# A two-layer graph kernel on one core: order of the attention blocks, of the last group's maxima and of the end; h's three parts read in place

## The chip, the cores and the metric

The kernel runs on one core of a Trainium2 chip. The metric is the device time of one execution in microseconds. Engines are called PE (TensorE, with its weight loads as PEld), DVE (VectorE), ACT (ScalarE), POOL (GpSimd) and SP (SyncE, which here only issues transfers).

## The reference

There are N = 4096 nodes with D = 128 features, and `adj` is a 4096 x 4096 int32 matrix of zeros and ones with one entry in 256 set.

```python
h = jnp.maximum(_layernorm(x, axis=-1), 0.0)
# layer 0: for each node the maximum of h over its neighbours, 0 without one
out0 = where(any(adj != 0), max over neighbours j of h[j], 0)
x = x + out0
h = jnp.maximum(_layernorm(x, axis=-1), 0.0)
# layer 1: attention over the neighbours
Wh = h @ W
e = leaky_relu(Wh @ a[:128] + (Wh @ a[128:]).T, 0.2)
attention = softmax(where(adj > 0, e, -9e15), axis=1)
x = x + elu(attention @ Wh)
```

## The kernel before

**Start.** x comes in four chunks of 8 row tiles. DVE takes mean and variance of each chunk. ACT norms chunks 0 to 2 (`relu_x`, L494) and DVE chunk 3 (L1280, L1282), all into `h_sb`, which is a view of `r_all`. Each chunk is stored to DRAM as `h_rows`, so that rows can be fetched from there by index. `split` (L962 to L971, once for each chunk, DVE) writes h as three bf16 numbers whose sum is h exactly, into `h3`: a cast, a difference, a cast, a difference.

**Layer 0, a loop over 32 row tiles t.** ACT turns the tile's adjacency into signs (L472). PE transposes them (`turn_signs`, L695), and ACT evicts the result as an fp8 mask (L479). PE forms running counts (`find_first`, L705), and ACT evicts from them a mask of the first neighbour in each column group of 128 (`first`, L485). PE multiplies `first` with the three parts of h, so that p_G holds the row of that first neighbour (`rows_of_first`, L734: 8 calls a tile, each with 4 column groups by 3 parts = 12 matmuls). DVE folds each result into the running maximum `acc` (`collect`, L979 and L982). All further neighbours are listed by `pack_all`, `pack_first` and DVE's sorting steps; POOL fetches the listed rows with indirect transfers (L424: 8 of the tile's own, L430: up to 8 shared by a group of 4 tiles), and DVE folds them in: `last_own` (L1118 to L1129), and `share` (L1140, 4 instructions for each of 8 shared rows). `finish_group` adds the maxima to x and takes mean and variance again, `scale` makes the factors of the norm, and ACT and PE make of it h2, `r_all`, `lam` and `Whg` for this group of 4 tiles (`turn_h2`, `make_s`, `make_t`, `make_Wh`). The order on PE, ACT and DVE is written out by hand in their three programs, and each engine runs its own strictly in that order.

**Layer 1, four blocks s of 8 row tiles.** DVE makes a weight tile (`weigh`, L1305: 128 x 1024 numbers, 32 for each block, into `WB` = 4 buffers); PE multiplies it with `Whg[:, j]` (`attend`, L851: 8 matmuls in fp32, which the profile shows as 16 instructions). Blocks take turns in the two halves of PSUM (psA, psB). Within block 0 the last two groups of layer 0 are still finished: before weigh 2 (group 6 and the own rows of tile 30), before weigh 9 (own rows of tile 31) and before weigh 12 (all 8 `share` of group 7, `finish_group`, `scale`). After each block DVE runs `divide` (L1312 to L1316), which waits until PE has used all of the block's weights; only then come the weigh steps of the next block. ACT evicts both signs of the block (L627, L631) and takes the exponential (L644), and POOL combines them with x in three tensor operations (L459, L460, L464). The masks `M` are loaded a block ahead.

**End.** After the last block DVE and ACT share the work in halves of 4 tiles, SP stores each half (L351), and then 13 small DVE instructions (L1377 to L1390) judge whether a list ran over; one matmul (L891) and L1392 make `redo`. All engines wait for `redo`, read it and skip a large fallback branch.

## Time and profile before

| what | value |
|---|---|
| median of 3 runs | 728.8 us (728.58 to 731.6) |
| profiled execution | 728.91 us |
| its span, first to last instruction | 727.1 us |
| around the span | 1.8 us |
| granted PE clock, mean | 0.969 |
| busy, PE / DVE / ACT / POOL | 635.6 / 620.0 / 434.2 / 334.7 us |

The busy shares are means over stages with different limits: layer 0 runs to about 448 us, block 0 to 527.7 us, and the other three blocks to 712.5 us. Matmuls are pipelined, so PE's busy time says less than the spacing of its matmuls.

### The profile page before, as it was taken

How to read it: one execution, taken by the hardware profiler on the slowest of the kernel's cores; microseconds unless marked ns; L12 is line 12 of the kernel's file. 1: busy time of each engine (PE TensorE's matmuls, PEld its weight loads, DVE VectorE, ACT ScalarE, POOL GpSimd, SP SyncE). 2: the span in 40 equal slices, each digit the busy share in tenths (PEclk: the TensorE clock that was granted, in tenths of full speed). 3: DMA queues.
4: the chain of work that ended last, by engine and by line, in shares of the span. 5: the costliest groups of instructions: out<-in, count | busy, mean ns of one | idle time of the engine just before them, and what ended most of it. 6: DMA issues, size and time to landing. Idle time of an engine off the chain costs nothing.

```text
span 727.1 us, 21374 instructions
## 1 busy us (share of the span) xinstructions
PE 635.6 (87%) x8679; PEld 573.8 (79%) x8679; DVE 620.0 (85%) x1878; ACT 434.2 (60%) x527; POOL 334.7 (46%) x343
## 2 busy tenths in 40 slices
PE   0599999899999999998999977779989989989992
PEld 0478887787878778787787867779989988988991
DVE  5967989999999999999999999995498769759764
ACT  4889999999899898997998955342020020011001
POOL 5007677677677675776776766400031022005000
PEclk9979999999999999999999996989999999999997
DMA  9857749649568487388496376200231061001001
GB/s 319 296 215 269 279 150 393 239 155 380 191 243 302 176 316 285 115 313 333 139 329 249 115 294 223 79 1 1 78 155 31 1 232 30 2 1 30 1 1 32
DMA packets 35607, 127.07 MB, mean 175 GB/s; under 512 B 6144, under 2 KB 18688, under 8 KB 31408
## 3 DMA queue, kind: packets, MB, share of 16 engines
q1 hardware_dynamic: 23328, 105.52, 38.7%
q0 software_dynamic: 9056, 18.56, 8.4%
q10 hardware_dynamic: 3120, 1.57, 0.7%
q8 instruction: 69, 1.13, 0.6%
q14 instruction: 34, 0.28, 0.1%
HBM read 104.60 MB, written 21.04 MB: 173 GB/s over the span
## 4 chain that ended last, share of the span: by engine, by line
PE 50%; DVE 28%; ACT 11%; issue 6%; DMA 3%; DVEq 1%; ACTq 0%; POOL 0%; POOLq 0%
PE psB L851 13%; PE psA L851 12%; PE psB L734 11%; DVE weights L1305 7%; DVE acc L982 5%; DVE row_max L1140 4%; PE psA L705 4%; ACT arena L485 3%; ACT arena L472 3%; PE psA L695 3%; ACT arena L479 3%; DMA G<-h_rows,idx 2%; PE psB L717 2%; PE psB L722 2%; DVE acc L1121 2%
## 5 line engine op out<-in xcount | busy, mean ns | idle before, releaser
L424 POOL DMA_INDIRECT G<-h_rows,idx x256 | 265.8, 1038 | 141.7 <-issue 110.3
L734 PE MATMUL psB<-h,arena 128*128 128x128 bf16 x3072 | 216.4, 221 | 11.9 <-DVE acc L982 9.9
L1305 DVE SCALAR_TENSOR_TENSOR weights<-r_all,lam,arena 128x1024 f32<-128x1024 f32 x128 | 178.9, 1428 | 38.8 <-PE psA L851 21.4
L734 PEld LDWEIGHTS psB<-h,arena 128*128 128x128 fp8e4 x3072 | 182.0, 99 | 29.1 <-DVE acc L982 20.6
L982 DVE TENSOR_TENSOR acc<-acc,psB 128x512 f32<-128x512 f32 x224 | 152.3, 680 | 22.4 <-PE psB L734 19.9
L485 ACT ACTIVATE arena<-psA 128x1024 fp8e4<-128x1024 f32 x128 | 132.8, 1037 | 10.0 <-PE psA L705 10.0
L851 PE MATMUL psA<-Whg,weights 128*128 128x129 f32 x1024 | 123.2, 284 | 14.2 <-DVE weights L1305 14.2
L851 PEld LDWEIGHTS psA<-Whg,weights 128*128 128x128 f32 x1024 | 121.5, 200 | 16.5 <-issue 14.6
L479 ACT ACTIVATE arena<-psA 128x1024 fp8e4<-128x1024 bf16 x128 | 130.4, 1031 | 5.6 <-PE psA L695 4.1
L851 PE MATMUL psB<-Whg,weights 128*128 128x129 f32 x1024 | 115.6, 275 | 7.0 <-DVE weights L1305 7.0
L851 PEld LDWEIGHTS psB<-Whg,weights 128*128 128x128 f32 x1024 | 114.7, 192 | 7.9 <-issue 5.5
L472 ACT ACTIVATE arena<-arena 128x4096 bf16<-128x4096 int32 x32 | 116.2, 3633 | 0.0
L705 PE MATMUL psA<-arena,prefix_b 128*128 128x512 fp8e4 x256 | 77.8, 386 | 17.5 <-ACT arena L479 7.6
L459 POOL TENSOR_TENSOR h<-h,x_sb 128x1024 f32<-128x1024 f32 x3 | 8.9, 2983 | 167.7 <-ACT h L644 167.7
L695 PEld LDWEIGHTS psA<-ident_b,arena 128*128 128x128 bf16 x1024 | 67.6, 101 | 22.3 <-ACT arena L472 5.5
L695 PE MATMUL psA<-ident_b,arena 128*128 128x128 bf16 x1024 | 81.1, 225 | 4.1 <-ACT arena L472 3.7
L1140 DVE SCALAR_TENSOR_TENSOR row_max<-G,owner,row_max 128x128 f32<-128x128 f32 x256 | 71.7, 343 | 0.0
L627 ACT ACTIVATE h<-psB,neg_rden 128x128 f32<-128x128 f32 x12 | 3.3, 378 | 111.9 <-DVE neg_rden L1316 111.9
L627 ACT ACTIVATE h<-psA,neg_rden 128x128 f32<-128x128 f32 x16 | 4.3, 383 | 76.2 <-DVE neg_rden L1316 76.2
L717 PEld LDWEIGHTS psB<-pack_b,arena 128*128 128x128 fp8e4 x1024 | 35.2, 96 | 8.9
L722 PE MATMUL psB<-pack_b,arena 128*128 128x10 bf16 x1024 | 39.7, 167 | 0.7 <-ACT arena L485 0.7
L705 PEld LDWEIGHTS psA<-arena,prefix_b 128*128 128x128 bf16 x256 | 17.9, 97 | 27.4 <-issue 18.4
(160 smaller groups left out, 598.2 us busy)
## 6 DMA issues: line engine op xcount, KB each, us to landing
arena<-in_adj SPq DMA_DIRECT2D x32, 2048.0 KB
maskT_rows<-arena SPq DMA_DIRECT2D x32, 512.0 KB
arena<-maskT_rows SPq DMA_DIRECT2D x4, 4096.0 KB, 14.3
G<-h_rows,idx POOLq DMA_INDIRECT x256
x_sb<-in_x SPq DMA_DIRECT2D x4, 512.0 KB, 6.3
h_rows<-r_all ACTq DMA_DIRECT2D x3, 512.0 KB, 8.0
out<-h SPq DMA_DIRECT2D x3, 512.0 KB, 3.2
h_rows<-r_all SPq DMA_DIRECT2D x1, 512.0 KB, 4.2
```

What stands on the lines that cost most here:

```text
L424: pool.indirect_dma_start(own_rows[:, b, k, :], None, h_ext, bass.IndirectOffsetOnAxis(ap=idx[:, b, k:k + 1], axis=0), bounds_check=N + P ...
L472: act.activation(sign[:, t % 2], adj_t[:, t % 2], ACT.Sign, accum_out=sign_sum[:, t:t + 1]).then_inc(sign_ready, 1)
L479: act.activation(maskT[:, t % 2, k * TS:(k + 1) * TS, :], p_T[k % 2], ACT.Relu, saturate=False).then_inc(T_copied, 1)
L485: act.activation(first[:, t % 2, k * TS:(k + 1) * TS, :], p_Q, ACT.Relu, saturate=False).then_inc(Q_copied, 1)
L695: last = pe.transpose(p_T[k % 2][:, s * P:(s + 1) * P], sign[:, t % 2, j * P:(j + 1) * P], ident_b[:])
L705: last = pe.matmul(p_Q[:, h * 512:(h + 1) * 512], prefix_b[:], maskT[:, t % 2, j:j + GB, :], start=True, stop=True)
L722: last = pe.matmul(keys_of(j), first[:, t % 2, j, :], pack_b[:, 1, :], start=False, stop=j == T - 1, skip_group_check=True)
L734: last = pe.matmul(p_G[c % 2][:, s * P:(s + 1) * P], first[:, t % 2, j, :], h3[:, j, part, :], start=part == 0, stop=part == 2)
L851: last = pe.matmul(att[s % 2][:, i // 2, i % 2 * D1:(i % 2 + 1) * D1], weights[:, n % WB, i * P:(i + 1) * P], Whg[:, j, :], start=(j == 0 ...
L982: V.tensor_tensor(acc_of(t), acc_of(t), p_G[c % 2], ALU.max).then_inc(first_used, 1)
L1140: V.scalar_tensor_tensor(row_max[:, b, q, :], shared_rows[:, b, k, :], owner[:, b, q, k:k + 1], row_max[:, b, q, :], ALU.mult, ALU.max).th ...
L1305: V.scalar_tensor_tensor(weights[:, n % WB, :].rearrange("p (i r) -> p i r", i=SB), r_all[:, SP_ROWS * s:SP_ROWS * (s + 1)].rearrange("p ( ...
```

## The change

1. **h in place.** `h_sb`, the three parts of h and `elu` move into one buffer `hx`; `left` has a place of its own for all 32 tiles (in `weights`, which is unused in layer 0). Part 0 is the upper 16 bits of each fp32 word of h, part 1 the upper 16 bits of each word of `left`, both read where they stand, with a step of 4 bytes; part 2 is a packed bf16 array. `split` has no casts and two differences.
2. **Start.** ACT norms chunks 0 and 1, DVE chunk 2, POOL chunk 3. PE runs `rows_of_first(0, 2)` and `(0, 3)` before `turn_signs(1, 0)` and no longer in the loop.
3. **Last group.** `last_own(31)` comes before weigh 7; the 8 `share` of group 7 come one each before weigh 10 to 17, `finish_group` before weigh 18, `scale` before weigh 20. On PE `turn_h2(7)` to `make_Wh(7)` move from j = 18 to 21 to j = 22 to 26.
4. **Block changes.** `divide(s - 1)` comes before weigh 3 of block s.
5. **End.** In the last block PE runs the last 4 weight tiles first for row tiles 0 to 3 and then for 4 to 7, and DVE and ACT finish the first half while PE works on the second. The judgement of the lists moves before weigh 8 of block 3; `redo` is made before the last combining instruction; SP waits for its stores after the branch.

```diff
-    LATE = 3
+    LATE = 2
...
-        h3 = sb("h3", [P, T, 3, D], BF16)
+        hx = sb("hx", [P, 6 * SP_ROWS])
...
+        h_sb = hx[:, 0:N].rearrange("p (t d) -> p t d", t=T)
+        left = weights[:].rearrange("p b i -> p (b i)").rearrange("p (t d) -> p t d", t=T)
+        upper = lambda v: v.bitcast(BF16).rearrange("p (t d u) -> p t d u", t=T, u=2)[:, :, :, 1]
+        h3 = (upper(hx[:, 0:N]), upper(weights[:].rearrange("p b i -> p (b i)")),
+              hx[:, N:N + N // 2].bitcast(BF16).rearrange("p (t d) -> p t d", t=T))
...
@@ def _(sp):
-            for h in range(2):
-                sp.wait_ge(out_stored[h], 16 * (NS // 2 + (h == b)))
...
+            all_stored()
...
@@ def _(pool):
+            c = XC - 1
+            pool.wait_ge(shift_ready, XC)
+            for t in range(c * XT, T):
+                last = pool.tensor_scalar(h_sb[:, t, :], x_sb[:, t, :], rstd[:, t:t + 1], shift[:, t:t + 1], ALU.mult, ALU.add)
+            last.then_inc(pool_scaled, 1)
+            pool.wait_ge(pool_scaled, 1)
+            pool.drain()
+            pool.tensor_scalar(h_sb[:, c * XT:T], h_sb[:, c * XT:T], 0.0, None, ALU.max).then_inc(h_late[1], 1)
...
@@ def _(act):
-            relu_x(2)
...
+            for h in range(2):
+                act.wait_ge(half_divisor, h + 1)
+                for i in range(HB * h, HB * h + 2):
+                    last = take_low(s, i)
+                last.then_inc(low_ready, 1)
+                act.wait_ge(high_ready, h + 1)
+                for i in range(HB * h + 2, HB * (h + 1)):
+                    take_low(s, i)
+                act.drain()
+                act.activation(elu[:, b, 0, HB * h:HB * (h + 1)], elu[:, b, 0, HB * h:HB * (h + 1)], ACT.Exp, scale=-1.0).then_inc(half_exp, 1)
...
@@ def rows_of_first(t, c):
-                        last = pe.matmul(p_G[c % 2][:, s * P:(s + 1) * P], first[:, t % 2, j, :], h3[:, j, part, :],
+                        last = pe.matmul(p_G[c % 2][:, s * P:(s + 1) * P], first[:, t % 2, j, :], h3[part][:, j, :],
...
-            for c in range(2):
+            for c in range(4):
                 rows_of_first(0, c)
...
+            for h in range(2):
+                for j in range(T - WB, T):
+                    last = attend(NS - 1, j, HB * h, HB * (h + 1))
+                last.then_inc(half_summed, 1)
...
@@ def split(c):
-                then(V.tensor_copy(h3[:, tiles, 0, :], h_sb[:, tiles]))
-                then(V.tensor_tensor(left, h_sb[:, tiles], h3[:, tiles, 0, :], ALU.subtract))
-                then(V.tensor_copy(h3[:, tiles, 1, :], left))
-                then(V.tensor_tensor(h3[:, tiles, 2, :], left, h3[:, tiles, 1, :], ALU.subtract).then_inc(h3_ready, 1))
+                then(V.tensor_tensor(left[:, tiles], h_sb[:, tiles], h3[0][:, tiles], ALU.subtract))
+                V.tensor_tensor(h3[2][:, tiles], left[:, tiles], h3[1][:, tiles], ALU.subtract).then_inc(h3_ready, 1)
...
@@ def _(dve), block 0
-                if j == 9:
+                if j == 7:
                     last_own(T - 1)
-                if j == 12:
-                    for k in range(SHARED):
-                        share(NG - 1, k)
+                if 10 <= j < 10 + SHARED:
+                    share(NG - 1, j - 10)
+                if j == 10 + SHARED:
                     finish_group(NG - 1)
+                if j == 12 + SHARED:
                     scale(NG - 1)
...
-            divide(0)
             for s in range(1, NS):
...
                 for j in range(T):
+                    if j == WB - 1:
+                        divide(s - 1)
+                    if s == NS - 1 and j == T // 4:
+                        judge_lists()
                     weigh(s, j)
-                divide(s)
...
@@ the last block on DVE
+            for h in range(2):
+                half = slice(HB * h, HB * (h + 1))
+                divide_half(h)
+                for bank in (2 * h + 1, 2 * h):
+                    if bank == 2 * h:
+                        dve.wait_ge(low_ready, h + 1)
+                    for i in range(2 * bank, 2 * bank + 2):
+                        t = SB * s + i
+                        last = V.tensor_scalar(elu[:, b, 1, i, :], att[b][:, bank, i % 2 * D1:i % 2 * D1 + D], rden[:, t:t + 1], 0.0,
+                                               ALU.mult, ALU.max)
+                    if bank > 2 * h:
+                        last.then_inc(high_ready, 1)
+                dve.drain()
+                then(V.tensor_tensor(elu[:, b, 1, half], elu[:, b, 1, half], x_sb[:, SB * s + HB * h:SB * s + HB * (h + 1), :], ALU.add))
                 if h:
+                    dve.wait_ge(lost_sum, 1)
+                    V.tensor_scalar(redo[:], p_lost, 0.5, None, ALU.is_gt).then_inc(redo_known, 1)
+                dve.wait_ge(half_exp, h + 1)
                 V.scalar_tensor_tensor(elu[:, b, 2, half], elu[:, b, 0, half], -1.0, elu[:, b, 1, half],
                                        ALU.add, ALU.add).then_inc(half_out, 1)
```

`divide_half` is `divide` for four row tiles with the tests of the sums' range beside it, and `judge_lists` holds the other 9 small judging instructions.

## Rows read from the trace of the kernel before

**Rows 1.** Windows: length, busy (count) of PE PEld DVE ACT POOL, PEclk, DMA share, GB/s.

```profile
172.34:223.85 51.51, 48.28 (x832) 41.16 (x830) 49.89 (x208) 47.70 (x50) 37.95 (x38) 1.00 0.72 259
...
449.59:482.10 32.51, 28.57 (x214) 27.75 (x214) 30.78 (x75) 15.62 (x39) 11.39 (x11) 0.89 0.28 106
...
486.32:527.70 41.38, 41.38 (x342) 40.73 (x342) 23.99 (x19) 4.47 (x10) 0.00 (x0) 0.94 0.11 40
527.75:588.35 60.60, 57.68 (x512) 57.33 (x512) 46.78 (x36) 5.29 (x17) 9.67 (x3) 1.00 0.22 79
588.35:650.45 62.10, 57.95 (x512) 57.40 (x512) 46.95 (x37) 5.29 (x17) 9.44 (x3) 1.00 0.13 51
650.45:712.51 62.06, 57.95 (x512) 57.40 (x512) 46.94 (x36) 5.29 (x17) 9.40 (x3) 1.00 0.03 10
```

**Rows 2.** Timeline of the start: start us, us, engine, line, tiles, count [idle before].

```profile
18.43 0.17 DVE L959 SCALAR_TENSOR_TENSOR shift<-mv,rstd 128x8 f32<-128x8 f32 x1
...
21.78 3.18 ACT L494 ACTIVATE r_all<-x_sb,shift,rstd 128x128 f32<-128x128 f32 x8
21.93 1.89 PE L695 MATMUL psA<-ident_b,arena 128*128 128x128 bf16 x16 [3.01 <-ACT arena L472]
...
25.41 1.94 ACT L479 ACTIVATE arena<-psA 128x1024 fp8e4<-128x1024 bf16 x2 [0.46 <-ACT r_all L494]
...
34.84 2.72 PE L734 MATMUL psB<-h,arena 128*128 128x128 bf16 x24
...
38.27 1.89 PE L695 MATMUL psA<-ident_b,arena 128*128 128x128 bf16 x16 [0.70 <-ACT arena L472]
38.96 0.69 DVE L979 COPY acc<-psB 128x512 f32<-128x512 f32 x1 [0.26 <-issue]
```

**Rows 3.** Groups of DVE from 0 to 45 us: count | busy, mean ns | idle before.

```profile
L971 DVE TENSOR_TENSOR h<-weights,h 128x1024 bf16<-128x1024 f32 x4 | 4.9, 1226 | 0.3
...
L970 DVE CAST h<-weights 128x1024 bf16<-128x1024 f32 x4 | 2.8, 694 | 0.3
```

**Rows 4.** Chain that ended last, two pieces: start us, us, what.

```profile
96.02 0.69 PE psB L734 x12
...
667.54 44.95 PE psB L851 x400
```

**Rows 5.** Timeline of block 0.

```profile
473.56 8.48 DVE L1140 SCALAR_TENSOR_TENSOR row_max<-G,owner,row_max 128x128 f32<-128x128 f32 x32
...
478.37 3.74 PE L851 MATMUL psA<-Whg,weights 128*128 128x129 f32 x32
...
484.90 4.87 DVE L1305 SCALAR_TENSOR_TENSOR weights<-r_all,lam,arena 128x1024 f32<-128x1024 f32 x4
```

**Rows 6.** Timeline after the change to block 2, and two weigh steps of block 3.

```profile
589.48 17.14 DVE L1305 SCALAR_TENSOR_TENSOR weights<-r_all,lam,arena 128x1024 f32<-128x1024 f32 x9 [0.19 <-issue]
...
590.91 10.96 PE L851 MATMUL psA<-Whg,weights 128*128 128x129 f32 x96 [2.60 <-DVE weights L1305]
...
594.76 2.99 POOL L459 TENSOR_TENSOR h<-h,x_sb 128x1024 f32<-128x1024 f32 x1 [45.03 <-ACT h L644]
...
601.19 3.14 POOL L464 TENSOR_TENSOR h<-h 128x1024 f32<-128x1024 f32 x1
...
680.35 1.28 DVE L1305 SCALAR_TENSOR_TENSOR weights<-r_all,lam,arena 128x1024 f32<-128x1024 f32 x1 [0.50 <-PE psB L851]
...
705.37 1.28 DVE L1305 SCALAR_TENSOR_TENSOR weights<-r_all,lam,arena 128x1024 f32<-128x1024 f32 x1 [0.50 <-PE psB L851]
```

**Rows 7.** Timeline of the end.

```profile
712.51 0.17 DVE L1312 COPY dens<-psB 128x8 f32<-128x8 f32 x1 [5.86 <-PE psB L851]
...
718.18 0.69 DVE L1374 SCALAR_TENSOR_TENSOR h<-h 128x512 f32<-128x512 f32 x1
...
721.68 0.15 DVE L1392 TENSOR_SCALAR redo<-psB 1x1 int32<-1x1 f32 x1 [0.28 <-PE psB L891]
```

**Rows 8.** DMA issues: queue, count, KB each, median us to landing.

```profile
out<-h SPq DMA_DIRECT2D x2, 256.0 KB, 2.3
```

More of the change, by code:

```diff
@@ L212, in gnn_layers @@
         h_ready = sem("h_ready")
-        h_late = sem("h_late")
+        h_late = [sem(f"h_late{c}") for c in range(XC - LATE)]
+        pool_scaled = sem("pool_scaled")
         h_stored = sem("h_stored")
@@ L646, in _ @@
             s, b = NS - 1, (NS - 1) % 2
-            act.wait_ge(divisor_ready, NS)
             act.wait_ge(out_ready, NS - 2)
-            for i in range(HB, SB):
-                take_low(s, i)
-            act.drain()
-            act.wait_ge(low_ready, 1)
-            act.activation(elu[:, b, 0, 0:HB], elu[:, b, 0, 0:HB], ACT.Exp).then_inc(low_exp, 1)
-            act.activation(elu[:, b, 0, HB:SB], elu[:, b, 0, HB:SB], ACT.Exp, scale=-1.0).then_inc(high_exp, 1)
-            for i in range(HB, SB):
-                last = take_high(s, i)
-            last.then_inc(high_ready, 1)
+            for h in range(2):
[8 more added lines that the diff above has]
+                act.activation(elu[:, b, 0, HB * h:HB * (h + 1)], elu[:, b, 0, HB * h:HB * (h + 1)], ACT.Exp, scale=-1.0).then_inc(half_exp, 1)
             act.wait_ge(redo_known, 1)
@@ L845, in _, with attend @@
             turn_counts(NG - 1)
-            def attend(s, j):
+            def attend(s, j, first=0, end=SB):
                 n = T * s + j
                 pe.wait_ge(w_ready, n + 1)
-                for i in range(SB):
+                for i in range(first, end):
                     last = pe.matmul(att[s % 2][:, i // 2, i % 2 * D1:(i % 2 + 1) * D1], weights[:, n % WB, i * P:(i + 1) * P],
@@ L853, in attend @@
                                      skip_group_check=True)
-                last.then_inc(w_used, 1)
+                return last
             pe.wait_ge(T_copied, CT * T)
@@ L886, in _ @@
                     pe.wait_ge(att_free, s - 1)
-                for j in range(T):
-                    attend(s, j)
+                for j in range(T if s < NS - 1 else T - WB):
+                    attend(s, j).then_inc(w_used, 1)
+            for h in range(2):
+                for j in range(T - WB, T):
+                    last = attend(NS - 1, j, HB * h, HB * (h + 1))
+                last.then_inc(half_summed, 1)
             pe.wait_ge(lost_ready, 1)
-            pe.wait_ge(high_ready, 1)
-            pe.matmul(p_grp[0:1, 0:1], lost_row[:, 0:1], ones[:, 0:1], start=True, stop=True).then_inc(lost_sum, 1)
+            pe.wait_ge(att_free, NS - 1)
+            pe.matmul(p_lost, lost_row[:, 0:1], ones[:, 0:1], start=True, stop=True).then_inc(lost_sum, 1)
             pe.wait_ge(redo_known, 1)
@@ L1278, in _ @@
             dve.drain()
-            for t in range(LATE * XT, T):
+            for t in range(LATE * XT, (LATE + 1) * XT):
                 V.tensor_scalar(h_sb[:, t, :], x_sb[:, t, :], rstd[:, t:t + 1], shift[:, t:t + 1], ALU.mult, ALU.add)
             dve.drain()
-            then(V.tensor_scalar(h_sb[:, LATE * XT:T], h_sb[:, LATE * XT:T], 0.0, None, ALU.max).then_inc(h_late, 1))
+            then(V.tensor_scalar(h_sb[:, LATE * XT:(LATE + 1) * XT], h_sb[:, LATE * XT:(LATE + 1) * XT], 0.0, None, ALU.max).then_inc(h_late[0], 1))
             split(0)
@@ L1357, in _ @@
             dve.wait_ge(out_stored[b], 16 * (NS // 2 - 1))
-            for i in range(HB):
-                t = SB * s + i
-                last = V.tensor_scalar(elu[:, b, 0, i, :], att[b][:, i // 2, i % 2 * D1:i % 2 * D1 + D], rden[:, t:t + 1], 0.0,
-                                       ALU.mult, ALU.min)
-            then(last.then_inc(low_ready, 1))
-            for i in range(HB):
-                t = SB * s + i
-                V.tensor_scalar(elu[:, b, 1, i, :], att[b][:, i // 2, i % 2 * D1:i % 2 * D1 + D], rden[:, t:t + 1], 0.0,
-                                ALU.mult, ALU.max)
@@ L1367, in _ @@
-            dve.drain()
-            for h, ready in ((0, low_exp), (1, high_exp)):
-                half = slice(HB * h, HB * (h + 1))
+            for h in range(2):
+                half = slice(HB * h, HB * (h + 1))
+                divide_half(h)
[8 more added lines that the diff above has]
+                        last.then_inc(high_ready, 1)
+                dve.drain()
+                then(V.tensor_tensor(elu[:, b, 1, half], elu[:, b, 1, half], x_sb[:, SB * s + HB * h:SB * s + HB * (h + 1), :], ALU.add))
@@ L1375, in _ @@
                                        ALU.add, ALU.add).then_inc(half_out, 1)
-            V.tensor_scalar(g_col[:], dens[:], LEAST_DEN, None, ALU.is_ge)
-            V.tensor_scalar(lam[:], dens[:], MOST_DEN, None, ALU.is_le)
-            then(V.tensor_reduce(n_group[:], n_over[:].rearrange("p (g q) -> p g q", q=GR), axis=X, op=ALU.add))
-            V.tensor_tensor(n_over[:], n_over[:], counts[:, :, 1], ALU.subtract)
-            V.tensor_tensor(lost[:, T:2 * T], sign_sum[:], counts[:, :, 0], ALU.not_equal)
```

82 lines of the change are left out of this document (51 added, 31 removed).

## The prediction

> **What bounds the kernel now.** I read the windows first, stage by stage, since the mean shares mix stages with different limits. In layer 0 (first window of [rows 1]) DVE is busy 49.9 of 51.5 us, PE 48.3 and ACT 47.7: three programs in a fixed order, each nearly full, DVE the fullest. Nothing in the change takes DVE work out of that loop, so I expect a gain there only from an earlier start, and a loss if PE's matmuls get longer. In the last three blocks PE is the bound, but not all of the time: they take 60.6, 62.1 and 62.1 us [rows 1]. In undisturbed stretches weigh steps start every (705.37 - 680.35) / 14 = 1.787 us, each after 0.50 us of waiting for PE [rows 6], so 32 weight tiles are worth 57.2 us of PE, and the three blocks lose 184.8 - 171.6 = 13.2 us. The timeline says where: PE starts block 2 after 2.60 us without a weight tile [rows 6], because `divide` stands ahead of the first weigh. After that PE has no lead of filled buffers when POOL combines the block before. Nine weigh steps then take 17.14 us in place of 9 x 1.28 = 11.5. POOL's three operations run from 594.76 to 604.33, 3.19 us each. The 7.6 us outside them hold six clean steps, so inside them DVE gets through one weigh for each POOL operation, one in 3.2 us, against PE's 1.787.
>
> In block 0 the timeline shows PE finishing what it has at 478.37 + 3.74 = 482.1 and starting again at 486.3 (the windows' bounds), while DVE runs 32 `share` instructions in one go and `finish_group` after them: 473.56 to 484.90 without one weigh [rows 5]. PE's clock is at half (1.2 GHz) for part of 486.3 to 527.7, after that idle stretch (0.94 on average) [rows 1]. At the end, PE's last product is there at 712.5, `redo` at 721.83 [rows 7], and the span ends 5.3 us later: 14.6 us behind PE.
>
> **Part by part.** All sums are against the profiled execution, 728.9 us (span 727.1, and 1.8 around it); the median of the runs is 728.8, so I take the two as the same.
>
> *h in place, in the loop.* Two of three matmuls of L734 get a moving operand that is read at a step of 4 bytes. No row shows such a read. The packed one takes 0.69 / 12 = 57.5 ns [rows 4]. The nearest row with 4-byte words is the fp32 matmul, 44.95 / 400 = 112 ns for 129 columns [rows 4], which may be slow for the words or for the fp32 arithmetic. So the bounds are 0 and 54 ns for each of 2048 matmuls, 0 to 111 us. Below nothing is excluded: no work is saved on PE. I take 0: the fp32 row's pace has a reason of its own, since a product of fp32 numbers needs more than one pass, and the bytes fetched are the same word once in either case. The Trainium skill (SBUF — State Buffer, the box on cachelines in the section on the DMA port swizzle) says that SBUF is read in lines of 16 bytes and that a second hit in a line gives the full rate, so bf16 may be read with a step of up to 8 elements for free. A step of 2 elements hits each line four times, and by that rule the sum keeps its 0, by the fp32 row it would get up to 111 us. No run here shows it yet.
>
> *Start.* ACT loses L494 for chunk 2, 3.18 us, which stood ahead of the first mask eviction at 25.41; now that waits for the transposes of the first quarter, 21.93 + 1.89 / 2 = 22.9 [rows 2]. ACT's chain starts 2.5 us earlier. On DVE each split loses two casts of 0.69 and three drains of about 0.07 and is 2.5 us in place of 4.1 [rows 3]; four save 6.4, so DVE is free for tile 0 near 32.5 instead of 38.96, and PE's first rows come near 34.84 - 2.4 + 1.4 = 33.8. But PE now runs four `rows_of_first` (24 matmuls took 2.72 us, 113 ns each, so at the 1.2 GHz level [rows 2]) before it turns tile 1's signs: 32.4 + 4 x 1.36 = 37.9, against 38.27 before and 35.8 when ACT has the signs ready. The last two must also wait until DVE has collected the first two, at about 34.6 and 36.1; that fits into the same time. So of ACT's 2.5 us between 0.4 (half clock) and 2.4 (full clock) stay. I take 1.0; every engine's first loops then shift by it, as the loop is bound by ACT and PE first and by DVE later, one feeding the other. The transfer of chunk 3 of h stands on SP ahead of the next adjacency load, which now waits for POOL. POOL has 9 instructions on chunk 3 from 18.6 on [rows 2]: two passes over 1024 numbers, which at its price for two inputs, 3.0 each [rows 6], are 6 us, done near 25; DVE wants them at about 30 and the signs of tile 2 are taken after 45. At twice the price the cover is just gone, and each us more delays tile 0 by one. Bounds of the start: +1 to -3.
>
> *Last group.* Each of weigh 10 to 17 gets one `share` of 8.48 / 8 = 1.06 us ahead of it, so DVE's step is 1.06 + 1.24 = 2.30 [rows 5]. At 473.56 DVE had done `last_own` and weigh up to 11; with one share in the place of weigh 11, and 1.0 us of waits for PE filled by the earlier `last_own`, weigh 10 is done between 472.5 and 473.4, weigh 17 seven steps later, at 488.6 to 489.5. `finish_group` and `scale` took 484.90 - 482.04 = 2.9; without `scale` (0.5) weigh 18 is done at 492.2 to 493.1, weigh 20 at 495.2 to 496.1. PE starts tile 10 at 478.37 as before, and wants tile 17 at 490.9, tile 18 at 492.7, tile 20 at 496.2. So the queue of four buffers is emptied just as the burst ends, and PE waits 0 to 0.4 us in place of 4.2, with no cold stretch after it. PE's group matmuls: the 41.4 us from 486.3 hold 20 tiles (35.7) and, at a mean clock of 0.94, about 2.5 us lost to the half clock, which leaves 3.1 for them. PE then ends block 0 at 478.4 + 22 x 1.787 + 3.1 + 0.2 = 521.0 in place of 527.7: 6.7 us. Moved group matmuls: `make_Wh` now stands at j = 26, and weigh 28 waits for ACT's four evictions behind it, near 511.5, while PE wants tile 28 at about 513.7; that is covered by 0.9 us. Bounds 3.5 (PE starves for 2 us and its clock falls) to 7.5.
>
> *Block changes.* `divide` (1.0 us) now stands before weigh 3, which has to wait for the same thing, PE's last use of the old block. PE goes on without a gap: 3 x 2.6 = 7.8 us. What of the other 5.4? From a change at 0, weigh 3 to 5 are done by 4.9 and weigh 6 by 6.6. POOL starts at 6.4 as before (594.76 against the block's end at 588.35) [rows 1, 6]; weigh 7 is done at 9.8, 8 at 13.1 and 9 at 16.3, wanted at 12.5, 14.3 and 16.1. That is 0.2 us of wait for each block. In block 3 the 9 judging instructions (part of 13 in the 2.8 us between L1374's end at 718.87 and L1392 [rows 7]: 2 us) stand before weigh 8, where the margin is 1.2: another 0.5. I take 12.3 us. Bounds 7.8 (all lead lost) to 13.2.
>
> *End.* The second half of the last four tiles is 16 matmuls, 3.57 us, in which DVE and ACT do the first half: `divide_half` 1.2, four evictions 1.1, the sum 0.75, the combination 0.7, with 0.3 of waits for ACT about 4.0, so DVE comes 0.45 us late to the second half. Then 1.2 + 0.5 (range tests) + 1.2 + 0.75 and `redo`: 4.3 us behind PE's end, against 9.3. The same 5.3 us follow. The last store is issued near 5.1 and lands 2.3 us later [rows 8], at 7.5, inside the 9.6 of the other path. So the gain is 5.0; bounds 3 (the store and SP's exit come last) to 6.
>
> Sum: 1.0 + 6.7 + 12.3 + 5.0 = 25.0, and 728.9 - 25.0 = 703.9 us. Bounds of these four parts together: 728.9 - 29.7 = 699 to 728.9 - 13.3 = 715.6, of which the low end needs all four at their best; the likeliest case has its own range of 699 to 709.
>
> **Rivals.**
>
> *A, the strided read costs (ends slower).* Place: L734. By the fp32 row a `rows_of_first` is 8 x 54 = 0.43 us longer, a tile 3.5 us. A tile takes 12.9 us, of which DVE leaves 0.4 and PE's spacing about 1.1 (0.8 a tile is PE's idle time by [rows 1], and its busy time counts a little too much). So 2.4 us a tile times 31 tiles are 74 us, 778 us in all; with no cover 811. It decides from (25.0 / 31 + 1.1) / 64 = 30 ns for each strided matmul on: below that the kernel is still faster. For it speaks only the fp32 row, against it that the extra bytes lie in the lines that are read anyway. 12%. A small cost below that point (704 to 726): 4%.
>
> *B, the lead does not carry over POOL's operations.* If the port between DVE and POOL favours POOL more when DVE comes only every 1.787 us, or if weigh 3 is late, the stalls of 0.9 + 2.3 + 2.3 us stay and the judging adds 2: 704 + 7 = 711. For it speaks that in block 1 DVE needed 17 steps to get ahead; against it that PE's want inside POOL's 9.6 us is 5.4 tiles, DVE gives 3, and the lead is now nearly 4. 12%.
>
> *C, the shares starve PE.* DVE needs 2.30 for PE's 1.787; each us of lateness at weigh 10 is one of waiting at tile 18, and a fall of the clock there costs 2.5 more: 707 to 708, inside the likeliest range. 10%.
>
> *D, the end is bound by the stores.* If what follows `redo` overlaps but SP's own exit needs 4 us after the landing, the end gains 3: 706. 10%, also inside.
>
> **Numbers.** Forecast 703.9 us with C and D: 72%. B 12%, A 12%, small cost 4%. Range: from 697 to 713, which holds the first two; below 699 little is left, as all parts would have to be at their best. The chances by a bound of 0.5%, 3.6 us, which is about what this measurement can tell from no change: faster than 725.2: 0.72 + 0.12 + 0.03 = 0.87; slower 0.11; the same 0.02.
>
> **What would show it.** A group of 12 matmuls of L734's successor that still takes 0.69 us confirms the first part, 1.1 us refutes it. ACT's first mask eviction near 23.0, the second tile's signs turned at 36 to 38. No idle time of PE over 0.5 us between 478 and the end of PE's work; block changes at which PE's idle time is under 0.2 us; three blocks of 57.2 to 58 us. `redo` 4 to 5 us behind PE's last matmul of layer 1, the end 5.3 us after it. The prediction is wrong if tiles of layer 0 take over 12.9 us, if POOL's chunk 3 or SP's transfer of it holds up tile 0, or if PE's idle time at the block changes moves to weigh 7 to 10.

## The result and the profile after

The changed kernel takes 706.9 us (median of 4 runs, 705.06 to 708.35), the kernel before 730.0 in the same series (4 runs, 728.58 to 731.6). The ratio is 0.9682, with a 95% interval of 0.9648 to 0.9716: 23 us faster, where 25 were forecast. The profiled execution took 705.06 us, its span is 703.3 us, and the mean granted clock 0.984. So 23.8 us of span went (727.1 before), and the windows and the timeline share them out, with the forecast beside:

| part | before, us | after, us | gained | forecast | gained, second profiles |
|---|---|---|---|---|---|
| start and layer 0, to DVE's first weigh step in block 0 | 448.2 | 444.7 | 3.5 | 1.0 | 1.6 |
| block 0 from there to its end | 79.6 | 72.6 | 7.0 | 6.7 | 6.1 |
| blocks 1 to 3 | 184.8 | 176.6 | 8.2 | 12.3 | 9.9 |
| PE's last matmul to the end | 14.6 | 9.5 | 5.1 | 5.0 | 4.9 |

The last column comes from a second profile of each kernel (the last experiment), with spans of 728.6 and 706.2 us. Block 0 and the end came near the forecast. The start gained more than forecast, by an amount that differs between profiles, and the block changes are 4.1 us short, 2.4 in the second pair. The windows of the kernel after (length, busy time and count of PE, PEld, DVE, ACT and POOL, granted clock, DMA share, GB/s) say which block it is:

```profile
474.69:517.25 42.56, 42.56 (x378) 42.08 (x377) 32.98 (x50) 10.49 (x21) 0.00 (x0) 1.00 0.09 27
517.25:574.40 57.15, 57.15 (x514) 57.15 (x514) 46.18 (x36) 5.30 (x17) 9.10 (x3) 1.00 0.25 93
574.40:632.36 57.96, 57.43 (x515) 57.24 (x514) 46.70 (x36) 5.30 (x17) 8.88 (x3) 1.00 0.15 55
632.36:693.80 61.44, 59.09 (x513) 58.73 (x511) 46.78 (x58) 7.08 (x22) 8.07 (x3) 0.97 0.03 9
...
649.03:656.00 6.97, 6.97 (x47) 6.97 (x48) 6.02 (x5) 0.00 (x0) 0.00 (x0) 0.76 0.12 36
```

In block 1 PE is busy for the whole 57.15 us, the 57.2 that 32 weight tiles are worth; block 2 loses 0.8 us. Block 3 loses 4.2 us, 2.35 of them without work and the rest at a lower clock (0.76 over the 7 us behind the gap, against 1.00 for that block in [rows 1]). This second part is not steady. Seven profiles have this gap, of 2.35 or 2.36 us (this one, the kernel's second one and those of five experiments). In the other six the granted clock behind it is 1.00 and block 3 takes 59.7 to 60.1 us. The timeline of block 3 shows the gap:

```profile
641.25 3.33 POOL L480 TENSOR_TENSOR hx<-hx,ones 128x1024 f32<-128x1024 f32 x1
642.29 0.17 DVE L1335 TENSOR_REDUCE n_group<-n_over 128x8 f32<-128x32 f32 x1
642.54 2.08 DVE L1336 TENSOR_TENSOR n_over<-n_over,counts 128x32 f32<-128x32 f32 x1
...
644.72 2.35 POOL L484 TENSOR_TENSOR hx<-hx 128x1024 f32<-128x1024 f32 x1
644.90 0.18 DVE L1339 TENSOR_SCALAR_CACHE_REDUCE in_range<-dens 128x24 f32<-128x24 f32 x1
...
645.01 2.11 DVE L1340 TENSOR_TENSOR n_empty<-n_empty,n_over 128x32 f32<-128x32 f32 x1
...
649.03 15.19 PE L872 MATMUL psB<-Whg,weights 128*128 128x129 f32 x119 [2.35 <-DVE weights L1329]
```

L1336 and L1340 are two of the judging instructions. They handle 32 numbers a partition and take 2.08 and 2.11 us, and both end with the POOL operation that runs beside them: L1336 at 644.62 with L480 at 644.58, L1340 at 647.12 with L484 at 647.07. L1339, with one tensor operand, takes 0.18 us while L484 runs. So the judging, 642.29 to 647.79, took 5.5 us where I had forecast 2, and PE ran out of weight tiles. The Trainium skill (SBUF — State Buffer, section "SBUF: two separate sides") says that DVE and GpSimd share one pair of ports, that it is held for a whole instruction, and that a DVE instruction with two inputs in SBUF needs it: these rows agree, 2.1 us against 0.18.

The changes to blocks 1 and 2 look otherwise than in [rows 6]: PE goes on through the change without idle time and `divide` runs beside it. Block 1 has no wait at all. In block 2 a short one is left, nine weight tiles behind the change (0.53 us in the last row):

```profile
574.26 16.24 PE L872 MATMUL psA<-Whg,weights 128*128 128x129 f32 x144
574.46 0.17 DVE L1369 COPY dens<-psB 128x8 f32<-128x8 f32 x1 [0.50 <-PE psB L872]
...
581.61 16.55 DVE L1329 SCALAR_TENSOR_TENSOR weights<-r_all,lam,arena 128x1024 f32<-128x1024 f32 x9 [0.50 <-PE psA L872]
...
591.03 11.21 PE L872 MATMUL psA<-Whg,weights 128*128 128x129 f32 x98 [0.53 <-DVE weights L1329]
```

In block 0, where [rows 5] had all 32 `share` instructions in one go, four of them now stand between two weigh steps, and PE is never idle from 474.69 to 517.25, the window above. Weigh 28 waits 6.11 us for ACT's evictions behind `make_Wh`, as forecast (until 507.7, where 511.5 was forecast), and PE doesn't notice:

```profile
475.40 1.13 DVE L1164 SCALAR_TENSOR_TENSOR row_max<-G,owner,row_max 128x128 f32<-128x128 f32 x4
476.68 1.29 DVE L1329 SCALAR_TENSOR_TENSOR weights<-r_all,lam,arena 128x1024 f32<-128x1024 f32 x1
...
507.74 7.26 DVE L1329 SCALAR_TENSOR_TENSOR weights<-r_all,lam,arena 128x1024 f32<-128x1024 f32 x6 [6.11 <-ACT Whg L562]
```

At the start, ACT evicts the first mask at 23.19 (forecast 22.9 to 23), DVE collects tile 0 at 33.80 (forecast 33.8, and 38.96 in [rows 2]), and PE turns the second tile's signs at 36.78 (forecast 36 to 38). Between the last two PE's clock rises: a matmul takes 0.11 us up to 35.5 and 0.06 after it. POOL's nine instructions were slower than I took them to be, done at 28.94 and not near 25:

```profile
18.89 6.10 POOL L433 TENSOR_SCALAR hx<-x_sb,rstd,shift 128x128 f32<-128x128 f32 x8 [2.19 <-DVE shift L985]
...
25.19 3.75 POOL L437 TENSOR_SCALAR hx<-hx 128x1024 f32<-128x1024 f32 x1 [0.19 <-POOL hx L433]
...
26.38 1.90 DVE L995 TENSOR_TENSOR hx<-weights 128x1024 bf16<-128x1024 f32 x1
...
30.63 1.22 DVE L994 TENSOR_TENSOR weights<-hx 128x1024 f32<-128x1024 f32 x1
...
33.80 0.69 DVE L1003 COPY acc<-psB 128x512 f32<-128x512 f32 x1 [0.65 <-PE psB L753]
...
36.78 1.05 PE L714 MATMUL psA<-ident_b,arena 128*128 128x128 bf16 x16
```

DVE wanted chunk 3 at 30.63, so 1.7 us of cover were left. One `split` instruction (L995 above) took 1.90 instead of 1.23 beside POOL's last one, and the next, at 28.20, took its usual 1.21: this POOL operation, with one input in SBUF and a constant, doesn't hold DVE as L480 and L484 do. It reads SBUF too, so the hold for a whole instruction, which the rows of block 3 show, is not what these rows show.

At the end the order of things is that of the forecast, to some tenths:

```profile
690.38 0.16 DVE L1350 COPY dens<-psB 128x4 f32<-128x4 f32 x1 [2.39 <-PE psB L872]
...
694.26 0.15 DVE L1350 COPY dens<-psB 128x4 f32<-128x4 f32 x1
...
697.52 0.15 DVE L1436 TENSOR_SCALAR redo<-psA 1x1 int32<-1x1 f32 x1
697.59 0.67 DVE L1438 SCALAR_TENSOR_TENSOR hx<-hx 128x512 f32<-128x512 f32 x1
```

`redo` is there 3.9 us behind PE's last matmul at 693.8 (forecast 4.3), and the span ends at 703.3. SP's waits after 686 us are now mainly for the store, and behind it 0.3 us for PE's queue:

```profile
SPq L363 <- DMA out<-hx: 3.3, 1, 3.3
SPq L62 <- PEq L62: 0.3, 1, 0.3
```

### The profile page after: what moved, and what is told of

It reads as the page before. It is cut to its first block, busy times and chain, and to the rows that moved or that the text cites. A ratio compares the mean times of both kernels' runs of the same rounds, so it can differ in the third digit from the quotient of the medians.

```text
span 703.3 us, 21369 instructions
## 1 busy us (share of the span) xinstructions
PE 630.5 (90%) x8679; PEld 571.0 (81%) x8679; DVE 613.0 (87%) x1883; ACT 431.5 (61%) x519; POOL 342.3 (49%) x352
## 3 DMA queue, kind: packets, MB, share of 16 engines
q10 hardware_dynamic: 2080, 1.05, 0.5%
## 4 chain that ended last, share of the span: by engine, by line
PE 58%; DVE 25%; ACT 8%; issue 6%; DMA 2%; DVEq 0%; ACTq 0%; POOL 0%; POOLq 0%
PE psB L872 15%; PE psA L872 15%; PE psB L753 12%; DVE acc L1006 6%; PE psA L724 4%; DVE row_max L1164 4%; PE psA L714 3%; ACT arena L505 3%; ACT arena L499 3%; DVE weights L1329 2%; PE psB L736 2%; PE psB L741 2%; DVE acc L1145 2%; PE psB L782 1%; DMA G<-h_rows,idx 1%
## 5 line engine op out<-in xcount | busy, mean ns | idle before, releaser
L753 PE MATMUL psB<-hx,arena 128*128 128x128 bf16 x2048 | 217.4, 219 | 12.4 <-DVE acc L1006 10.4
L1329 DVE SCALAR_TENSOR_TENSOR weights<-r_all,lam,arena 128x1024 f32<-128x1024 f32 x128 | 173.3, 1378 | 40.9 <-PE psB L872 20.8
L753 PE MATMUL psB<-weights,arena 128*128 128x128 bf16 x1024 | 187.9, 219 | 0.0
L753 PEld LDWEIGHTS psB<-hx,arena 128*128 128x128 fp8e4 x2048 | 165.7, 96 | 26.3 <-DVE acc L1006 20.9
L1006 DVE TENSOR_TENSOR acc<-acc,psB 128x512 f32<-128x512 f32 x224 | 152.3, 680 | 24.6 <-PE psB L753 22.4
L872 PE MATMUL psA<-Whg,weights 128*128 128x129 f32 x1024 | 121.0, 281 | 5.4 <-DVE weights L1329 5.4
L753 PEld LDWEIGHTS psB<-weights,arena 128*128 128x128 fp8e4 x1024 | 99.2, 97 | 3.3 <-issue 1.6
L479 POOL TENSOR_TENSOR hx<-hx,x_sb 128x1024 f32<-128x1024 f32 x3 | 7.3, 2431 | 154.3 <-ACT hx L663 154.3
L714 PE MATMUL psA<-ident_b,arena 128*128 128x128 bf16 x1024 | 78.7, 221 | 3.9 <-ACT arena L492 3.7
L646 ACT ACTIVATE hx<-psB,neg_rden 128x128 f32<-128x128 f32 x16 | 4.6, 375 | 106.8 <-DVE neg_rden L1361 54.8
L646 ACT ACTIVATE hx<-psA,neg_rden 128x128 f32<-128x128 f32 x16 | 4.4, 384 | 63.2 <-DVE neg_rden L1373 63.2
```

The source lines that it names most:

```text
L714: last = pe.transpose(p_T[k % 2][:, s * P:(s + 1) * P], sign[:, t % 2, j * P:(j + 1) * P], ident_b[:])
L753: last = pe.matmul(p_G[c % 2][:, s * P:(s + 1) * P], first[:, t % 2, j, :], h3[part][:, j, :], start=part == 0, stop=part == 2)
L872: last = pe.matmul(att[s % 2][:, i // 2, i % 2 * D1:(i % 2 + 1) * D1], weights[:, n % WB, i * P:(i + 1) * P], Whg[:, j, :], start=(j == 0 ...
L1006: V.tensor_tensor(acc_of(t), acc_of(t), p_G[c % 2], ALU.max).then_inc(first_used, 1)
L1329: V.scalar_tensor_tensor(weights[:, n % WB, :].rearrange("p (i r) -> p i r", i=SB), r_all[:, SP_ROWS * s:SP_ROWS * (s + 1)].rearrange("p ( ...
```

## The experiments

All are the changed kernel with the edit that is shown; medians and ratios are against the kernel before on the same chip.

### The judging moved to weigh 16

```diff
-                    if s == NS - 1 and j == T // 4:
+                    if s == NS - 1 and j == T // 2:
                         judge_lists()
```

> The changed kernel with one edit: the 9 judging instructions stand before weigh 16 of block 3 in place of weigh 8. In the changed kernel's trace they take from 642.29 to 647.79 (5.5 us), of which the two tensor_tensor instructions L1336 and L1340 take 2.08 and 2.11 us, while POOL's combining operations run; PE then idles 2.35 us and its clock is at half for 3.4 us, which is 1.7 us more. Theory (the two wait for POOL's operations, the rest is the lack of lead): where POOL is idle both take about 0.19, the whole 1.9 us, PE does not idle, block 3 takes 57.2 to 57.9 us in place of 61.5, and the time falls by about 4.1 us, to a ratio of 0.962 to 0.963 against the kernel before. Rival (the instructions are long of themselves, since the lists they read are far apart or newly used): they take 5.5 us there too, the lead of 4 buffers and 0.5 us a step hides some of it, and 1 to 2 us stay.

Measured: 703.64 us, ratio 0.9638 [0.9596, 0.9680], 3.3 us below the 706.91 of the changed kernel, where 4.1 were expected. Block 3 takes 57.9 us. In the timeline the same two instructions, with POOL idle:

```profile
657.78 0.19 DVE L1336 TENSOR_TENSOR n_over<-n_over,counts 128x32 f32<-128x32 f32 x1
...
658.35 0.19 DVE L1340 TENSOR_TENSOR n_empty<-n_empty,n_over 128x32 f32<-128x32 f32 x1
```

The whole judging takes 657.53 to 659.22, 1.7 us, against 5.5. That their length comes from POOL's operations is shown. The place of the judging costs 3.5 us of block 3 against the first profile of the changed kernel (61.4), and 1.8 against those in which the clock stayed up (59.7); the medians' 3.3 us hold layer 0's scatter too.

### Parts 0 and 1 of h packed again

The casts come back, and all three parts are packed arrays of bf16.

```diff
-        h3 = (upper(hx[:, 0:N]), upper(weights[:].rearrange("p b i -> p (b i)")),
+        h3 = (packed[:, 0], packed[:, 1],
...
-                then(V.tensor_tensor(left[:, tiles], h_sb[:, tiles], h3[0][:, tiles], ALU.subtract))
-                V.tensor_tensor(h3[2][:, tiles], left[:, tiles], h3[1][:, tiles], ALU.subtract).then_inc(h3_ready, 1)
+                then(V.tensor_copy(h3[0][:, tiles], h_sb[:, tiles]))
+                then(V.tensor_tensor(left, h_sb[:, tiles], h3[0][:, tiles], ALU.subtract))
+                then(V.tensor_copy(h3[1][:, tiles], left))
+                then(V.tensor_tensor(h3[2][:, tiles], left, h3[1][:, tiles], ALU.subtract).then_inc(h3_ready, 1))
```

> The changed kernel with h's parts 0 and 1 packed as bf16 arrays again (two casts more in each split, all three with drains; the difference array is used anew for each chunk), everything else as changed. Theory (the read with a step of 4 bytes costs nothing on PE, the casts cost DVE time at the start): a call of 12 matmuls in layer 0 takes 0.69 us as in the changed kernel, tiles of layer 0 are as long as there, but DVE collects tile 0 first at about 40 us in place of 33.8, PE turns the signs of tile 1 only after two collects, near 43 in place of 36.8, and the first weigh and the end come 5 to 6 us later: ratio about 0.976. Rival (the strided read does cost a little in the loop): the loop from tile 1 to tile 31 gets shorter by more than 1 us and takes back part of it.

Measured: 713.61 us, ratio 0.9780 [0.9733, 0.9826]. Twelve matmuls in a row on the critical chain take mostly 0.67 or 0.69 us with packed parts and 0.68 or 0.70 with parts read in place. Where no tile is held up, four tiles of layer 0 take 51.5 us packed and 51.65 in place, so the read with a step of 4 bytes costs about 0.04 us a tile, an estimated 1 us over the loop: almost nothing, where rival A had 3.5 us a tile. The rival of this experiment, over 1 us, is at that edge, and layer 0's scatter hides the difference in the sum. The loss of 6.7 us comes from the start. PE has formed two groups of tile 0 by 33.9 and must wait until DVE's last `split` is done:

```profile
38.51 1.22 DVE L999 TENSOR_TENSOR hx<-acc,weights 128x1024 bf16<-128x1024 f32 x1
39.99 0.69 DVE L1007 COPY acc<-psB 128x512 f32<-128x512 f32 x1 [0.26 <-issue]
...
40.83 0.37 PE L755 MATMUL psB<-weights,arena 128*128 128x128 bf16 x2 [6.92 <-DVE acc L1007]
```

Behind that idle time PE works at half clock (a matmul 0.11 us again), and turns the second tile's signs at 43.53, 6.7 us later than the changed kernel. That is more than the 5 to 6 expected, and later than the kernel before with the same casts (38.27): the order "all four groups of tile 0, then the signs" is cheap only where `split` is short. The two parts of the change depend on each other.

### `divide` back at the end of the block

```diff
-                    if j == WB - 1:
-                        divide(s - 1)
...
                     weigh(s, j)
+                if s < NS - 1:
+                    divide(s)
```

`divide(0)` stands after block 0's loop again.

> The changed kernel with divide back behind the last weigh of its block, everything else as changed. Theory (a gap of 2.6 us at each block change, and POOL's operations let DVE through only once in 3.2 us, so that a lead of four buffers is worth the rest): blocks 1 and 2 take 60.6 and 62.1 us again in place of 57.2 and 58.0, block 3 takes 61.5 + 2.6 and 2 or more for the lead, 66 to 67; the time rises by 12 to 13 us, ratio 0.985 to 0.987. Rival (only the gap counts, the stalls within the block come from elsewhere): blocks 1 and 2 take 59.8 and 60.6, block 3 64.1, 7.8 us in all.

Measured: 717.07 us, ratio 0.9825 [0.9779, 0.9871], 10.2 us above the changed kernel where 12 to 13 were expected; blocks 1 to 3 take 60.6, 62.1 and 63.0 us. The first two are those of [rows 1] to a tenth, with the same 2.60 us at the change:

```profile
579.55 0.17 DVE L1369 COPY dens<-psB 128x8 f32<-128x8 f32 x1 [5.86 <-PE psB L872]
...
582.11 10.96 PE L872 MATMUL psA<-Whg,weights 128*128 128x129 f32 x96 [2.60 <-DVE weights L1329]
...
593.38 2.05 PE L872 MATMUL psA<-Whg,weights 128*128 128x129 f32 x16 [0.32 <-DVE weights L1329]
...
596.67 3.50 PE L872 MATMUL psA<-Whg,weights 128*128 128x129 f32 x29 [1.24 <-DVE weights L1329]
```

So the place of `divide` is worth 3.4 us in block 1 and 4.1 in block 2. In block 3 I expected 66 to 67 us and it was 63.0: there weigh 8 comes so late that the judging falls behind POOL's last operation, and L1336 and L1340 take 0.19 us each.

### Larger steps of the read

In tiles 1 to 31 `rows_of_first` reads parts 0 and 1 with a step of 8, 16 or 32 bytes in three of every four calls (step 4, 8, 16 in bf16 numbers); the fourth call keeps 4 bytes, and part 2 stays packed. The numbers read are then others than h's.

```diff
-                        last = pe.matmul(..., first[:, t % 2, j, :], h3[part][:, j, :],
+                    if t and c % 4 == 1:
+                        for part in range(3):
+                            last = pe.matmul(..., first[:, t % 2, j, :], strided(part, j, 4) if part < 2 else h3[2][:, j, :],
```

> The changed kernel with other steps in the reads of parts 0 and 1 of h from tile 1 on: calls 0 and 4 of a tile read with 4 bytes as changed, calls 1 and 5 with 8 bytes, 2 and 6 with 16, 3 and 7 with 32; the values read are not the right ones, so layer 0's maxima over first neighbours are wrong. Theory (a line of 16 bytes holds the words of a step up to 8 bytes): 12 matmuls take 0.69 us at 4 and 8 bytes and more at 16 and 32. Rival 1 (the read is one access for each column whatever the step, and never the limit): 0.69 at all four. Rival 2 (by words of 4 bytes fetched in pairs): 8 bytes is slower already. If each of 8 strided matmuls in 12 took double, 1.15 us.

Measured: 876.2 us (one run). The groups of PE between 100 and 400 us (count | busy, mean ns | idle before); L774 is the step of 4 bytes, L760 of 8, L765 of 16, L770 of 32:

```profile
L770 PE MATMUL psB<-weights,arena 128*128 128x128 bf16 x132 | 54.3, 411 | 0.0
L765 PE MATMUL psB<-weights,arena 128*128 128x128 bf16 x130 | 52.8, 406 | 0.0
...
L760 PE MATMUL psB<-weights,arena 128*128 128x128 bf16 x132 | 38.1, 294 | 0.0
...
L774 PE MATMUL psB<-weights,arena 128*128 128x128 bf16 x132 | 25.1, 224 | 0.0
```

The durations hold the pipeline's depth as well; the spacing is plainer. In the timeline the starts of part 1's matmuls, one for each three, stand 0.17, 0.29, 0.51 and 0.52 us apart:

```profile
200.50 0.22 PE L774 MATMUL psB<-weights,arena 128*128 128x128 bf16 x1
...
200.67 0.22 PE L774 MATMUL psB<-weights,arena 128*128 128x128 bf16 x1
...
202.34 0.29 PE L760 MATMUL psB<-weights,arena 128*128 128x128 bf16 x1
...
202.63 0.29 PE L760 MATMUL psB<-weights,arena 128*128 128x128 bf16 x1
...
203.52 0.41 PE L765 MATMUL psB<-weights,arena 128*128 128x128 bf16 x1
...
204.03 0.41 PE L765 MATMUL psB<-weights,arena 128*128 128x128 bf16 x1
...
206.01 0.41 PE L770 MATMUL psB<-weights,arena 128*128 128x128 bf16 x1
...
206.53 0.41 PE L770 MATMUL psB<-weights,arena 128*128 128x128 bf16 x1
```

With 0.057 us for the packed part, each strided matmul takes 0.057, 0.117, 0.227 and 0.23 us: free at 4 bytes, twice the time at 8, four times at 16, and no more at 32. I had expected 8 bytes to be free, and that is refuted.

### Groups 2 and 3 of tile 0 back in the loop

```diff
-            for c in range(4):
+            for c in range(2):
                 rows_of_first(0, c)
...
-                if t:
-                    rows_of_first(t, 2)
+                rows_of_first(t, 2)
```

The same for group 3.

> The changed kernel with PE's calls rows_of_first(0, 2) and (0, 3) back inside the loop, behind the turning of tile 1's signs, everything else as changed. In the changed kernel PE turned tile 1's signs at 36.78 us, 1.5 us earlier than before, and its clock rose in the middle of the four calls. Theory (the calls are work on PE that stood between ACT's steps before; where they stand now they fill a time in which PE waits for the signs, and keep its clock up): PE turns the signs at 35.6, 1.2 us earlier than as changed, but DVE waits for the third call as before (3.4 us), the clock stays at half longer, and tile 3's signs are taken 0 to 1 us later than the changed kernel's 55.29: ratio 0.968 to 0.970. Rival (the order costs, because PE stands behind DVE's collects): tile 3's signs are taken 1 us earlier, and the end comes 1 us earlier, ratio 0.967.

Measured: 706.42 us, ratio 0.9693 [0.9663, 0.9722], the same as the changed kernel. The signs of tile 1 are turned at 35.87 in place of 36.78, ACT takes those of tile 3 at 55.10 in place of 55.29, and DVE is idle for 6.05 us instead (3.4 were expected), so the place of these two calls changes nothing that lasts.

### The shares in one go again

`last_own(31)` before weigh 9, then all 8 `share`, `finish_group` and `scale` before weigh 12, as before the change; PE's order stays the new one.

```diff
-                if 10 <= j < 10 + SHARED:
-                    share(NG - 1, j - 10)
-                if j == 10 + SHARED:
+                if j == 12:
+                    for k in range(SHARED):
+                        share(NG - 1, k)
                     finish_group(NG - 1)
-                if j == 12 + SHARED:
                     scale(NG - 1)
```

> The changed kernel with the eight shares, finish_group and scale of the last group in one stretch ahead of weigh 12 again, last_own ahead of weigh 9, PE's order as changed. Theory (the burst empties the four buffers; PE idles 4.2 us and its clock falls for some 5 us, which costs 2.5 more): the time from the first weigh to the end of block 0 grows from 72.5 us to 79, the ratio to 0.976 or 0.977. Rival (the block is bound by DVE's sum of work, so the order is worth only the idle stretch): 76.7 us, ratio 0.974.

Measured: 712.35 us, ratio 0.9755 [0.9731, 0.9779]. Block 0 takes 79.6 us from the first weigh step on, which is what it took before, and the stall is back:

```profile
473.22 8.49 DVE L1164 SCALAR_TENSOR_TENSOR row_max<-G,owner,row_max 128x128 f32<-128x128 f32 x32
...
486.00 16.17 PE L872 MATMUL psA<-Whg,weights 128*128 128x129 f32 x122 [4.22 <-DVE weights L1329]
```

### The end without halves

All 8 row tiles of the last four weight tiles are multiplied before DVE and ACT start.

```diff
-                for j in range(T if s < NS - 1 else T - WB):
+                for j in range(T if s < NS - 1 else T - 1):
                     attend(s, j).then_inc(w_used, 1)
...
-            for h in range(2):
-                for j in range(T - WB, T):
-                    last = attend(NS - 1, j, HB * h, HB * (h + 1))
-                last.then_inc(half_summed, 1)
+            attend(NS - 1, T - 1).then_inc(half_summed, 1)
```

> The changed kernel with PE running the last four weight tiles whole, so that DVE and ACT begin the first half only when all is summed; the order of the judging, of redo and of the stores is as changed. Theory (the first half's 3.9 us were hidden behind 3.57 us of matmuls): the end comes 3.6 us later, ratio 0.973. Rival (what follows redo, or the stores, hides some of it): under 2.5 us.

Measured: 709.75 us, ratio 0.9725 [0.9707, 0.9743]. PE ends at 694.5 and the span at 707.4, 12.9 us later and not 9.5, so the halves are worth 3.4 us of the 5.1 (2.8 by the medians):

```profile
694.66 0.16 DVE L1347 COPY dens<-psB 128x4 f32<-128x4 f32 x1 [5.96 <-PE psB L872]
```

### Judging at weigh 16, and ACT subtracts the 1

Beside the first experiment's edit, ACT does one of POOL's three operations after blocks 0 to 2.

```diff
+                act.drain()
+                act.activation(elu[:, b, 0], elu[:, b, 0], ACT.Copy, bias=-1.0).then_inc(one_less, 1)
...
-                pool.tensor_tensor(elu[:, b, 0], elu[:, b, 0], ones[:].unsqueeze(1).to_broadcast([P, SB, D]), ALU.subtract)
+                pool.wait_ge(one_less, s + 1)
```

> The changed kernel with two edits: the judging before weigh 16 of block 3 (as in the first experiment), and in blocks 0 to 2 ACT subtracts the 1 behind its exponential (one activation of 128 x 1024 more, about 1.1 us), so that POOL has two tensor operations in place of three. Theory (each of POOL's operations holds DVE's next weigh back for about 3.1 to 3.3 us, and the lead of four buffers covers two of them but not three): PE's waits of 0.53 us in blocks 2 and 3 vanish, all three blocks take 57.2 to 57.4 us, and against the first experiment the end comes 1.0 us earlier: ratio 0.962. Rival (the waits come from divide standing in the stream of weigh steps): they stay.

Measured: 702.16 us, ratio 0.9625 [0.9605, 0.9645], the fastest of all, 4.8 us below the changed kernel. PE has no wait left in blocks 1 and 2, and block 3 takes 57.35 us, so the three are 1.3 us shorter than in the first experiment:

```profile
518.65 57.34 PE L875 MATMUL psB<-Whg,weights 128*128 128x129 f32 x512
...
575.83 57.34 PE L875 MATMUL psA<-Whg,weights 128*128 128x129 f32 x512
```

### Both kernels once more

> The kernel before once more, unchanged, for a second profile. Among the profiles of kernels with the changed start the first weigh step lay between 444.6 and 447.8 us. Theory (layer 0 scatters by some us from run to run, for one kernel too): before's first weigh, 448.16 in its profile, lies between 447 and 450 here, and the gain of the start is to be read at tile 3's signs (58.20 before), which should repeat within 0.7 us, and not at the first weigh. Rival (before's layer 0 is steady, the changed one's scatter is due to the change): 448.1 to 448.3.

> The changed kernel once more, unchanged, for a second profile: tile 3's signs at 54.9 to 56.5 us, the first weigh at 444.6 to 447.8, block 0 from there 72.5 to 74.1 us, blocks 1 to 3 57.2, 58.0 and, with PE waiting for the judging again, 59.7 to 61.5 us, depending on whether its clock falls after that wait. If the first weigh repeats at 444.7 within 0.2, the scatter is between kernels and not between runs.

Measured: 730.33 and 707.98 us (one run each). DVE's first weigh step in block 0 starts at 450.98 and 449.42 us, 2.8 and 4.7 us later than in the first profiles of the same two kernels. My theory that layer 0 scatters holds, though both lie outside the ranges that I gave, and the rival of a steady kernel before is refuted. In the kernel before, DVE waits 5.1 us in layer 0 for the rows that POOL fetches, in place of 2.2, which is as much as the difference. In the changed kernel 1.4 of the 4.7 us lie ahead of tile 3's signs, and this wait grows by 1.1 (from 1.4 to 2.5 us); the other 2.2 are open.

Behind layer 0 the parts repeat within 0.7 us, but for one: block 0 takes 78.9 and 72.8 us, block 1 60.6 and 57.2, block 2 62.1 and 58.0. Block 3 of the changed kernel takes 59.7 us where the first profile had 61.4, because after the same gap of 2.35 us (651.63 to 653.98) the clock stayed up:

```profile
630.00:660.00 30.00, 27.65 (x247) 27.46 (x246) 26.04 (x31) 5.30 (x17) 8.07 (x3) 1.00 0.06 19
```

## Why the prediction was right, and where not

**h in place, in the loop.** Right but for 0.01 us in 12 matmuls (0.70 for 0.69): rival A (over 1.1 us) is out, and of the small cost that had 4% about 1 us over the loop is there. The reason was only half right. I had said that the extra bytes cost nothing because they lie in what is fetched anyway, which the experiment with larger steps bears out for a step of 4 bytes and denies for 8, where the time doubles. The rule of the Trainium skill that I had quoted (SBUF — State Buffer, the box on cachelines) would have made 8 and 16 bytes free as well; the measurement decides against it there. So the sum was saved by the step being 4 bytes. The spacing of 4-byte words alone doesn't explain the fp32 matmul's 112 ns, since a bf16 one steps over them in 57; what does is not tested.

**Start.** The milestones to 38 us were right, the term was too small. From ACT's 2.5 us I kept 1.0, because I counted PE's 48 matmuls at half clock. But in the first profile the matmuls of the last third ran at 2.4 GHz: PE worked from 32.2 without a gap and its clock rose at 35.5, so that the signs' transposes, too, took 1.05 us in place of the 1.89 of [rows 2]. That is 1.5 us at their start and 2.3 at their end. This is partly luck. In the second profile the granted clock is 0.50 from 32 to 38 us, and PE turns the signs at 37.73, near the 37.9 of the forecast. In the profile of the last edit (ACT subtracts the 1) it is 1.00 all through. At the signs of tile 3 the first profiles show 58.20 and 55.29 us, which is 2.9, and the second ones 58.33 and 56.65, which is 1.7; over both profiles of the kernel before and the seven with the changed start (54.90 to 56.65, mean 55.65) it is 2.6. The remainder up to 3.5 lies inside layer 0's own scatter of some us, whose cause is open in part. POOL's chunk took 10 us where the forecast's estimate was 6; the bound "twice the price, and the cover is gone" was the right one to hold.

**Last group.** Right: 7.0 for 6.7 (6.1 in the second pair), and the return to one go gives the 7.0 back in block 0 (5.4 between the medians). Rival C (shares starve PE) did not come: PE has no wait from 474.69 on.

**Block changes.** The step that was mis-sized is "the 9 judging instructions: 2 us, another 0.5". It measured 5.5 us, and block 3 lost 2.5 us in six of seven profiles in place of 0.7, and 4.2 in the first, where the clock fell behind the gap. I had priced them by [rows 7], where POOL is idle, and had in the same paragraph worked out from [rows 6] that DVE gets one weigh done for each POOL operation; I applied that to the weigh steps and not to the small instructions among them. The rest was right: 57.2 and 58.0 us for blocks 1 and 2, and 57.9 for block 3 once the judging is moved. Rival B named the judging as a cost of 2 us, but not the mechanism. The lead carried over POOL's operations but for 0.53 us in blocks 2 and 3, which vanished where POOL had one operation less. So two of my signs spoke against the forecast: PE's idle time went over 0.5 us, to 2.35, and what is left of it stands before weight tiles 8 and 9, inside the 7 to 10 that I had named as a sign of being wrong.

**End.** Right in its sum: 9.5 behind PE for 9.6 (9.1 in the second profile). `redo` came 0.4 us earlier than forecast, and the end 5.6 us behind it in place of 5.3, so two small misses hide each other. The store's landing took 3.3 us in place of the 2.3 of [rows 8], and it was not covered by 2 us, as I had it: SP waits 3.3 us for it and then 0.3 for PE's queue (2.8 and 0.4 in the second profile). So rival D had a point: the two paths end within some tenths of each other, and which of them sets the end is not shown.

So 25.0 became 23.8 of span as +2.5, +0.3, -4.1 and +0.1, and 22.4 in the second pair as +0.6, -0.6, -2.4 and -0.1 (to a rounding). The start's surplus, part of it scatter, covers more than half of the judging's loss in the first pair, and the clock, which came out otherwise in the second profile, moved both terms. That the sum came so near the forecast is in part luck.

## What to carry to other kernels

Price a moved instruction at its new place, beside what runs there: a DVE instruction with two inputs in SBUF next to a long POOL operation can cost what is left of that operation, however small it is (2.1 us for 0.19 here). Moving ahead of a block change what doesn't depend on it keeps PE's lead, and one `share` between two steps is cheaper than eight in a row. The eight left PE idle for 4.2 us, and in the three profiles that have this stretch the granted clock behind it was 0.64 to 0.76 over some 7 us. An operand may be read in place as the upper half of 4-byte words for almost nothing (0.01 us in 12 matmuls), but not at a wider step.

## What the runs showed of the hardware that I had not expected

- A matmul of 128 columns with a bf16 moving operand takes 57 ns at a step of 4 bytes, 117 at 8, 227 at 16 and 230 at 32.
- Two DVE instructions of 128 x 32 numbers took 2.08 and 2.11 us beside POOL's operations with two tensor inputs and 0.19 us without them; beside POOL's maximum with a constant, a `split` instruction with two inputs was held for 0.7 us at most.
- POOL's scaling of 128 x 128 numbers with two factors for each partition took 0.76 us each, and its maximum over 128 x 1024 numbers 3.75 us.
- One kernel's layer 0 ends up to 4.7 us apart in two runs, while blocks 0 to 2 behind it repeat within 0.7 us.
- After the same idle stretch of 2.35 us on PE the granted clock fell in one profile of seven (0.76 over 7 us), and stayed at 1.00 in six.
